# A transformer block in one kernel: reordering the halved first batch and the start of the second across four engines

**Trace summary.** How to read it: one execution, slowest core, us unless ns; L and a number is a source line. 1 busy time by engine, 2 the same in 40 slices (tenths; PEclk the granted TensorE clock), 3 DMA queues, 4 the chain that set the end, 5 groups by cost and what they waited for, 6 DMA issues and landing times.

```text
span 431.8 us, 7421 instructions
## 1 busy us (share of the span) xinstructions
PE 413.3 (96%) x2596; PEld 253.7 (59%) x2596; DVE 295.9 (69%) x692; ACT 207.4 (48%) x345; POOL 88.6 (21%) x114
## 2 busy tenths in 40 slices
PE   7889997689999999999999999999999999999997
PEld 4657886565456744585456744585456744574445
DVE  6798849767869586767869587767869584645112
ACT  4867365426833387126933387125933387114110
POOL 3683214030214002410223002410214001000000
PEclk9999999699999999999999999999999999999999
DMA  8501462105131232313241041313130040001001
GB/s 264 150 2 25 123 150 98 50 1 145 41 109 49 36 137 65 84 70 98 83 111 49 25 146 49 102 68 98 49 98 0 25 146 2 0 27 73 2 0 49
DMA packets 27565, 31.26 MB, mean 72 GB/s; under 512 B 8977, under 2 KB 23322, under 8 KB 27546
## 3 DMA queue, kind: packets, MB, share of 16 engines
q1 hardware_dynamic: 27522, 31.01, 24.1%
q10 hardware_dynamic: 24, 0.00, 0.0%
HBM read 22.55 MB, written 4.26 MB: 62 GB/s over the span
## 4 chain that ended last, share of the span: by engine, by line
PE 85%; DVE 6%; POOL 3%; ACT 3%; issue 2%; DVEq 0%; POOLq 0%; ACTq 0%
PE fbank L1532 56%; PE fbank L1556 11%; PE mbank L1505 6%; PE mbank L1400 4%; PE fbank L1465 3%; PE mbank L1516 2%; PE fbank L1488 1%; POOL w L471 1%; DVE xn L1030 1%; DVE square L973 1%; PE mbank L1434 1%; POOL x_biased L466 1%; DVE sum_xy L938 1%; POOL dist L479 1%; POOL rstd L445 1%
## 5 line engine op out<-in xcount | busy, mean ns | idle before, releaser
L1532 PE MATMUL fbank<-r,w 128*128 128x512 f16 x896 | 196.5, 379 | 0.0
L1532 PEld LDWEIGHTS fbank<-r,w 128*128 128x128 f16 x896 | 87.7, 98 | 103.1
L691 ACT ACTIVATE r<-fbank 128x512 f16<-128x512 f32 x112 | 65.9, 594 | 138.7 <-PE fbank L1532 138.7
L1087 DVE SCALAR_TENSOR_TENSOR r<-fbank,r 128x512 f16<-128x512 f32 x112 | 76.7, 689 | 56.1 <-ACT r L691 56.1
L1556 PE MATMUL fbank<-w,r 128*128 128x256 f16 x448 | 51.8, 273 | 0.0
L1532 PE MATMUL fbank<-h_t,w 128*128 128x512 f16 x224 | 49.5, 379 | 0.0
L479 POOL TENSOR_TENSOR dist<-dist,causal 128x128 f32<-128x128 f32 x28 | 13.0, 495 | 167.9 <-ACT dist L663 167.9
L1556 PEld LDWEIGHTS fbank<-w,r 128*128 128x128 f16 x448 | 43.8, 98 | 5.4 <-DVE r L1087 0.2
L657 ACT ACTIVATE square<-coords_wide,pos_neg 128x128 f32<-128x128 f32 (+3 forms) x56 | 36.6, 728 | 1.4 <-DMA coords_wide<-coords_dram 1.4
L1532 PEld LDWEIGHTS fbank<-h_t,w 128*128 128x128 f16 x224 | 21.9, 98 | 25.0
L1465 PE MATMUL fbank<-r,w 128*128 128x256 f16 x256 | 30.4, 277 | 0.8 <-DVE r L1068 0.7
(11 more groups left out here) (159 smaller groups left out, 466.6 us busy)
## 6 DMA issues: line engine op xcount, KB each, us to landing
coords_wide<-coords_dram SPq DMA_DIRECT2D x7, 768.0 KB, 4.7
x_keep<-L_attn_x_dram SPq DMA_DIRECT2D x8, 512.0 KB, 5.5
x_cur<-x_new SPq DMA_DIRECT2D x8, 512.0 KB, 2.9
out_dram<-y SPq DMA_DIRECT2D x15, 256.0 KB, 2.2
x_in<-L_attn_x_dram SPq DMA_DIRECT2D x7, 512.0 KB, 3.5
x_t<-L_attn_x_turned_dram SPq DMA_DIRECT2D x6, 512.0 KB, 3.5
norm_wide<-norms_dram SPq DMA_DIRECT2D x6, 512.0 KB, 4.6
k_bits<-L_ffn_k_dram SPq DMA_DIRECT2D x3, 512.0 KB, 7.1
```

Of the source, the lines that this page charges most:

```text
L691: nc.scalar.activation(r[:, 0, use % NF, :], fbank[use % FBANKS][:, :], ACT.Relu)\
L1087: nc.vector.scalar_tensor_tensor(out=r[:, 1, use % NF, :], in0=fbank[use % FBANKS][:, :], scalar=0.0, in1=r[:, 0, use % NF, :], op0=ALU.ma ...
L1532: last = nc.tensor.matmul(fbank[use % FBANKS][:, :], weights[:, k, m * P:(m + 1) * P], source[:, part, k, :], start=(k == 0 and part == 0) ...
```

**Starting point.**

- median of 3 runs: 437.32 us (433.51 to 437.39)
- profiled execution: 433.6 us, span 431.8 us
- busy in the span: TensorE 96%, VectorE 69%, ScalarE 48%, GpSimd 21%
- TensorE busy in 20 to 30 us: 7.64 us, granted clock 1.00
- TensorE busy in 70 to 80 us: 3.71 us, granted clock 0.79
- TensorE busy in 80 to 90 us: 10.00 us, granted clock 0.87
- TensorE busy in 90 to 100 us: 7.91 us, granted clock 1.00
- TensorE busy in 100 to 140 us: 40.00 us, granted clock 1.00

**Computes.**

```python
V = (x @ wv.T + bv).reshape(B, S, H, hd).transpose(0, 2, 1, 3)
pos = x @ w3d.T + b3d
dist = _pairwise_l2(pos)
scores = -dist[:, None, :, :] * scale
scores = jnp.where(causal[None, None], -jnp.inf, scores)
attn = jax.nn.softmax(scores, axis=-1)
out = jnp.einsum('bhqk,bhkd->bhqd', attn, V)
return out.transpose(0, 2, 1, 3).reshape(B, S, D) @ wo.T + bo
...
h = s0 * _conn_dense(k0, jnp.concatenate([x, -x], axis=-1))   # 512 x 1024, w = +1 or -1
h = s1 * _conn_dense(k1, jax.nn.relu(h) * 2)                  # 1024 x 1024
h = s2 * _conn_dense(k2, jax.nn.relu(h) * 2)                  # 1024 x 256
...
x = x + attention(_layernorm(x))
x = x + ffn(_layernorm(x))
```

**Change tried.** Only the order of work and the engine of some of it change; nothing is computed otherwise. On VectorE `z_squares` is cut in two: `z_differences` (four subtractions) now stands, for batch 1, behind the low parts of its values and ahead of the last hidden tile of the first half, and `z_squares` (the squaring) ahead of the second half's hidden tiles. Batch 1's positions are summed by TensorE into another bank before layer 1's fifth tile, and taken by VectorE after one residual instead of two. Batch 2's statistics (`ln1_stats(2)`, `ln1_var(2)`) go behind `first_h_lo(1)`, its `normalize1_t` behind two residuals of batch 1 and its `xn1_lo` behind four. GpSimd does batch 1's mask ahead of batch 2's centring. Of the eight tiles of `w1`, ScalarE makes three instead of one, one of them ahead of the first squares. TensorE makes the values of batch 2 around layer 1's last tile instead of behind it.

```diff
--- before.py
+++ after.py
@@ -518,26 +518,26 @@
             pool.wait_ge(k0_loaded, 16)
             pool.wait_ge(factors_made, 3)
             w0_minus_tile(1)
+            w1_tile(2)
             pool.wait_ge(consts_made, 1)
             first_mask(0)
             pool.wait_ge(keep_loaded, 16)
             pool.wait_ge(v_bias_made, 1)
             first_bias(0)
             pool.wait_ge(probs_done, 1)
-            for c in range(1, 5):
+            for c in range(4, 7):
                 w1_tile(c)
             rstd2_of_half(0)
             pool.wait_ge(xn2_done, HT)
-            for c in range(5, NF):
-                w1_tile(c)
+            w1_tile(7)
             first_mask(1)
             first_bias(1)
             rstd1_of(1)
             rstd2_of_half(1)
+            bias_x(1)
             rstd1_of(2)
-            bias_x(1)
+            mask(1)
             center(2)
-            mask(1)
             rstd2_of(1)
 
             def body(n, ahead):
@@ -586,11 +586,11 @@
                 nc.scalar.activation(v[:, 0, t, 0:D], banks[t][:, 0:D], ACT.Copy,
                                      scale=V_SCALE / (XN_SCALE * W_SCALE)).then_inc(v_hi_done, 1)
 
-            def first_squares(half):
+            def first_squares(half, axes=AXES):
 
                 act.wait_ge(pos_neg_done, half + 1)
-                for k, c in enumerate(AXES):
-
+                for c in axes:
+                    k = AXES.index(c)
                     act.wait_ge(coords_spread, half * COORDS + k + 1)
                     for kt, q, n in PIECES[half]:
                         at = piece_at(half, kt)
@@ -717,6 +717,7 @@
             act.wait_ge(k0_loaded, 16)
             act.wait_ge(factors_made, 3)
             w0_minus_tile(0)
+            w1_tile(0)
             act.wait_ge(powers_known, 1)
             first_squares(0)
             act.wait_ge(powers_known, 2)
@@ -725,17 +726,19 @@
                 act.wait_ge(wvo_summed, c + 1)
                 nc.scalar.activation(wvo[:, 0, c, 0:D], fbank[1 + c][:, 0:D], ACT.Copy, scale=factors[:, 0, 0:1])\
                     .then_inc(weights_hi_made, 1)
+            first_xn1_hi(1)
             first_distance(0)
-            first_xn1_hi(1)
             first_exponent(0)
             first_probs_high(0)
             v_hi(0, 0)
             v_hi(0, 1)
-            first_squares(1)
-            w1_tile(0)
+            first_squares(1, AXES[:2])
             v_hi(0, 2, late_v_banks)
             v_hi(0, 3, late_v_banks)
+            first_squares(1, AXES[2:])
+            w1_tile(1)
             first_h_hi(0)
+            w1_tile(3)
             for use in range(PAIRS):
                 first_relu_hi(0, use)
             first_distance(1)
@@ -753,9 +756,9 @@
 
             squares(1, 3)
             squares(1, 2)
+            squares(1, 1)
             first_relu_hi(1, 0)
             first_relu_hi(1, 1)
-            squares(1, 1)
             first_relu_hi(1, 2)
             first_relu_hi(1, 3)
             squares(1, 0)
@@ -766,10 +769,13 @@
             probs_high(1)
             first_relu_hi(1, PAIRS)
             xn1_hi(2)
-            for use in range(PAIRS + 1, 2 * PAIRS):
-                first_relu_hi(1, use)
-            for t in range(NT):
-                v_hi(2, t)
+            first_relu_hi(1, PAIRS + 1)
+            first_relu_hi(1, PAIRS + 2)
+            v_hi(2, 0)
+            v_hi(2, 1)
+            first_relu_hi(1, PAIRS + 3)
+            v_hi(2, 2)
+            v_hi(2, 3)
             h_hi(1)
 
             def body(n, attention, ahead):
@@ -920,7 +926,7 @@
                 dve.wait_ge(pos_summed, 3)
                 dve.wait_ge(squares_done, squares_before(1))
                 dve.wait_ge(first_z_squares_done, HT + NT)
-                positions(0, NT, mbank[0][:, 0:NT * COORDS].rearrange("p (t c) -> p t c", c=COORDS), bias_of(NT))
+                positions(0, NT, fbank[3][:, 0:NT * COORDS].rearrange("p (t c) -> p t c", c=COORDS), bias_of(NT))
 
             def positions_of(i, t, banks=2 * mbank):
                 dve.wait_ge(v_summed, i * NT + t + 1)
@@ -963,7 +969,7 @@
                                                in1=probs_hi[:, a:b], op0=ALU.mult, op1=ALU.subtract)\
                     .then_inc(probs_done, 1)
 
-            def z_squares(i):
+            def z_differences(i):
 
                 c = COORDS - 1
                 dve.wait_ge(coords_loaded, i * 16)
@@ -972,6 +978,10 @@
                 for kt in reversed(range(NT)):
                     nc.vector.tensor_scalar(square[:, c, ROW[kt]:ROW[kt] + SEQ - kt * P], coords_wide[:, kt * P:SEQ, c],
                                             pos_neg[:, kt, c:c + 1], None, ALU.add).then_inc(z_diff_done, 1)
+
+            def z_squares(i):
+
+                c = COORDS - 1
                 for h, (a, b) in enumerate(CHUNKS):
                     dve.wait_ge(z_diff_done, i * NT - (1 if h == 0 else 0))
                     nc.vector.tensor_tensor(square[:, c, a:b], square[:, c, a:b], square[:, c, a:b], ALU.mult)\
@@ -1208,8 +1218,8 @@
             first_positions(0)
             largest_of(1, wv_rows, wv_loaded)
             powers_of(0)
+            take_factors(0)
             first_sum_xy(0)
-            take_factors(0)
             first_sum_xyz(0)
             for c in range(ND):
 
@@ -1231,12 +1241,12 @@
                 residual(0, t)
                 ln2_stats(0, t)
             first_ln2_var(0)
-            w0_tile(1)
-            first_normalize2(0)
-            first_sum_xy(1)
-            first_h_lo(0)
             v_lo(0, 2, late_v_banks)
             v_lo(0, 3, late_v_banks)
+            first_normalize2(0)
+            w0_tile(1)
+            first_h_lo(0)
+            first_sum_xy(1)
             first_sum_xyz(1)
 
             dve.wait_ge(signs_made, 2)
@@ -1257,47 +1267,54 @@
             first_probs_low(1)
             first_relu_lo(0, PAIRS)
             second_xn1_lo()
-            for t in range(HT, NT):
+            softmax_factor(0, HT)
+            residual(0, HT)
+            ln2_stats(0, HT)
+            positions_of_second()
+            negate_pos(1)
+            for t in range(HT + 1, NT):
                 softmax_factor(0, t)
                 residual(0, t)
                 ln2_stats(0, t)
-            positions_of_second()
-            negate_pos(1)
             first_ln2_var(1)
             first_relu_lo(0, PAIRS + 1)
             first_normalize2(1)
-            ln1_stats(2)
-            ln1_var(2)
             first_relu_lo(0, PAIRS + 2)
             for t in range(NT):
                 v_lo(1, t)
+            z_differences(1)
             first_relu_lo(0, PAIRS + 3)
             first_h_lo(1)
+            ln1_stats(2)
+            ln1_var(2)
             first_finish(0)
+            z_squares(1)
 
             for use in range(PAIRS):
                 first_relu_lo(1, use)
-            z_squares(1)
             sums(1, 0)
             sums(1, 1)
-            normalize1_t(2)
             probs_low(1)
             first_relu_lo(1, PAIRS)
-            xn1_lo(2)
-            first_relu_lo(1, PAIRS + 1)
             for t in range(2):
                 softmax_factor(1, t)
                 residual(1, t)
                 ln2_stats(1, t)
-            first_relu_lo(1, PAIRS + 2)
+            normalize1_t(2)
+            first_relu_lo(1, PAIRS + 1)
             for t in range(2, NT):
                 softmax_factor(1, t)
                 residual(1, t)
                 ln2_stats(1, t)
             ln2_var(1)
+            xn1_lo(2)
+            first_relu_lo(1, PAIRS + 2)
+            for t in range(2):
+                v_lo(2, t)
+                positions_of(2, t)
             first_relu_lo(1, PAIRS + 3)
             normalize2(1)
-            for t in range(NT):
+            for t in range(2, NT):
                 v_lo(2, t)
                 positions_of(2, t)
             negate_pos(2)
@@ -1309,6 +1326,7 @@
                 for m in range(NF):
                     relu_lo(n, m)
                 if attention:
+                    z_differences(n + 1)
                     z_squares(n + 1)
                 relu_lo(n, NF)
                 if attention:
@@ -1672,10 +1690,9 @@
             pe.wait_ge(h_done, ND)
             for qt in range(HT, NT):
                 first_attend(qt)
+            pe.wait_ge(xn1_t_done, 2 * ND)
+            sum_positions(fbank[3], range(NT))
             first_layer1(0, 4)
-            pe.wait_ge(x1_done, HT + 1)
-            pe.wait_ge(xn1_t_done, 2 * ND)
-            sum_positions(mbank[0], range(NT))
             first_layer1(0, 5)
             pe.wait_ge(pos_done, 2 * NT)
             values(1, 0, D)
@@ -1701,13 +1718,13 @@
             attend(1, 2)
             attend(1, 3)
             first_layer1(1, 6)
-            first_layer1(1, 7)
             pe.wait_ge(x1_done, 2 * NT)
             values(2, 0)
             values(2, 1)
-            first_layer2(1, 0)
+            first_layer1(1, 7)
             values(2, 2)
             values(2, 3)
```

(1 more changed line is left out.)

**Estimate beforehand.** TensorE is busy almost without a break from 100 us, so only waits in the start count. About 4 + 1 + 0.75 us gained, 2 and 3 lost: 1 net, perhaps 1 to 2 of clock; 435.0 us, range 430.5 to 438.5.

**Outcome.** New time over old: 0.9879, so faster.

The changed kernel took 429.72 us (median of 6 runs, 428.75 to 430.71); the kernel before took 435.2 us (median of 6 runs, 433.51 to 437.39; three of them gave the 437.32 us of before). The ratio is 0.9879, with an interval of 0.9846 to 0.9913: faster by 1.2%. The profiled execution of the changed kernel took 429.83 us, with a span of 428.0 us.

A forecast was written before the change was run, and what follows sets the result against it.

The forecast's parts named there:

- 1 to 2 us of clock: TensorE's granted clock, seen falling behind the wait ahead of batch 1's attention: perhaps 1 to 2 us gained.
- the price of the differences in their new place: On VectorE, ahead of the first half's last hidden tile: not free there; 3.56 us is the only duration given.
- the landing of the coordinates: Batch 1's coordinates, which the moved differences need, were said to land near 54 us at best.
- hold the second layer: VectorE would hold the first half's last hidden tile, and the second layer behind it: about 2 us lost.
- the chain itself: VectorE's work ahead of batch 1's attention: without the differences, attention starts 3.5 to 4 us earlier.
- The early stretch: Near 25 us, VectorE's first moment and root freed of work beside them: first half starts about 1 us earlier.
- the wait of 0.75 us at batch 1's values: TensorE's wait at 52.44 us: moving the statistics pays back its 0.75 us.
- The cost at the other end: Batch 2's normalising behind two residuals: TensorE waits 4 to 5 us for batch 2's values, 3 us lost.

**Why the prediction was wrong.**

The prediction gave 435.0 us with a range of 430.5 to 438.5 and held "within 1%" the likeliest (0.61, against 0.31 for "faster by over 1%", which came). The kernel went from 435.2 to 429.72 us, 0.8 us below the range. The prediction set out from 437.32 us, the median of three runs; six gave 435.2, so most of the fall to 435.0 was only in that start. The saving that its terms add up to was 1 us, with perhaps 1 to 2 us of clock; the two profiles lie 3.8 us apart.

**The main cause** of the gain is that the z differences and squares of batch 1 (four subtractions and two squarings) no longer stand between the last hidden tile and the sums on VectorE. Before, the sums began at 70.06 us, 4.86 us behind the last hidden tile:

```profile
63.91 1.29 DVE L1068 SCALAR_TENSOR_TENSOR r<-fbank,r 128x512 f16<-128x512 f32 x2 [1.20 <-ACT r L646]
...
68.59 1.56 DVE L977 TENSOR_TENSOR square<-square 128x768 f32<-128x768 f32 x2
70.06 0.96 DVE L938 SCALAR_TENSOR_TENSOR sum_xy<-square 128x768 f32<-128x768 f32 x1
```

After, they began at 62.79 us, right behind it, and TensorE's wait ahead of batch 1's attention went from 6.29 to 1.29 us. Moved alone in the kernel before, with nothing else of the change, the differences and squares gave 430.5 us against 434.71, a ratio of 0.9915 (0.9883 to 0.9947), so 0.85% of the 1.21%. Put back alone in the changed kernel, they raised the time from 429.72 to 431.89 us (ratio to the kernel before 0.9946 instead of 0.9879, intervals apart). The differences and the squares were moved together in both; what each is worth alone no run shows.

**The step that failed** was the price of the differences in their new place. The prediction's only price for them is the row of the old place, 3.56 us. It put the landing of the coordinates near 54 us at best and had VectorE hold the second layer for about 2 us, which took away half of what the earlier attention gives. The differences started at 53.26 us with no wait for the coordinates, took 1.50 us, and the layer was not held: its 32 matmuls ran in 3.66 us, as before. At 3.56 us the last hidden tile would have been ready at 57.51 us (53.26 + 3.56 + 0.69); TensorE wants it behind 12 of the 32 matmuls, near 55.84 us (with the move alone those 12 took 1.47 us and the wait came there). So the old price would have cost about 1.7 us, an estimate from these rows, and is nearly all of the 2 us. The old row was not the price of the work alone. GpSimd's centring of batch 2 (65.27 to 67.92 us) ran beside it. With the centring made to wait for the differences, and nothing else touched, they took 1.49 us in the old place. The time did not fall by that, as said below. The trace of before held the true price: the same four instructions of the next batch, on the same line of VectorE's timeline, with no centring beside them:

```profile
107.22 1.47 DVE L973 TENSOR_SCALAR square<-coords_wide,pos_neg 128x128 f32<-128x128 f32 x4
```

The batch after that took 1.49 us.

By the Trainium skill, GPSIMD Engine Reference, section "Key points", GpSimd shares its SBUF interfaces with VectorE and contends with VectorE instructions in a two-port mode or with two inputs in SBUF. The runs agree that they contend: 1.49 us alone, 3.56 us beside the centring. The differences read one tensor each, and in which mode they ran no run shows.

**The second size that was off** was the chain itself. The prediction set 3.5 to 4 us for the differences leaving it, and nothing for the squares. From the start of the second half's first layer to the sums it was 10.61 us before (59.45 to 70.06) and 4.93 us after (57.86 to 62.79), so 5.7 us: the differences, the squares (which also moved ahead of the hidden tiles) and a wait of TensorE on VectorE of 0.69 us. That wait stayed in the kernel with the move alone and was gone with the differences put back, so it belongs to the other moves. With the 1.6 us by which that layer starts earlier, attention comes 7.33 us earlier; the prediction's terms made it 3.75.

**What was right.** The early stretch gave what was said: with GpSimd's weight tiles apart, VectorE's first moment took 0.16 us instead of 1.05, the root 0.72 instead of 1.69, and the first half's layers began 0.65 us earlier (28.95 instead of 29.60; about 1 was said), though no run made that move alone; the wait of 0.75 us at batch 1's values went, as forecast. The cost at the other end was right too: batch 2's normalising behind two residuals left TensorE waiting 4.26 us for batch 2's values (4 to 5 said). From attention's start to batch 1's own layers it took 19.72 us before and 23.26 after, 3.5 us given back (3 said): 2.75 us of it in longer waits (4.26 and 0.58 against 0.98 and 1.11 us), the rest in the clock. The clock, of which the prediction hoped for 1 to 2 us, gave nothing: it fell to 0.66 in the 10 us around the new wait, and 2.5 us went there against about 1.7 before. That the give-back sits in this wait was shown by moving the last tile of layer 1 ahead of batch 2's values again: wait 2.52 us, clock 1.00, and 426.94 us.

**Relief from contention is a part of the gain, and it overlaps with the move.** With the differences and squares put back in the changed kernel, the stretch from the second half's first layer to the sums was 7.80 us (57.77 to 65.57): of the 5.7 us, 2.1 go because the centring no longer runs beside the differences, 0.7 with TensorE's wait, and the last 2.9 with the move itself. But relief is worth something only where the centring finds idle time. Where it was only made to wait for the differences, it ran beside squares and sums instead and the time stayed (ratio 1.003, 0.9994 to 1.0066); with the move alone it met a sum too, which took 1.93 us instead of 0.96. In the changed kernel it falls, but for its last 0.2 us, into the 4.11 us in which VectorE waits for ScalarE.

**What stays open.** The profiles account for 3.8 us, the medians for 5.5. The profile of before is near that kernel's quickest run, and no second trace of that kernel shows where its usual run loses the other 1.7 us. Longer falls of the clock are a candidate that the runs bear out only in part: of the 20 later runs of that kernel, the 13 with a mean granted clock of 0.991 or 0.992 have a median of 433.88 us and the 7 with 0.984 or 0.988 one of 435.25, but the 13 alone spread from 432.54 to 436.05.

**What to carry to other kernels.**

The duration in a row is that of the work in its place, with its neighbours: before a piece is priced for a new place, look at the same line in other stretches, and at what ran beside it on the engine that can slow it (here GpSimd beside VectorE, 3.56 us instead of 1.49). Removing one overlap between such engines only helps if the work falls into time in which the other engine waits; otherwise it meets the next instruction. And follow a shortened chain to its next wait: here more than 3 of 7 us went back because TensorE's list asked for the next batch's values before there were any.

**What the runs showed of the hardware that was not expected.**

Both engines pay for the overlap, and in these traces it falls on single instructions. Beside the centring two of the four differences took as long as ever (0.30 and 0.56 us); the other two took 1.43 and 1.52 us instead of 0.39 and 0.50, each about as long as one centring instruction (1.30 and 1.38 us). Where the centring was made to wait for the differences, GpSimd paid first: VectorE's squares and first sum kept their times (1.56 and 0.96 us) while GpSimd's first centring instruction took 3.40 us; only then did two sums take 1.93 and 1.77 us instead of 0.96 and 0.69, and the two centring instructions took 5.36 us instead of 2.65.

What a fall of TensorE's clock costs did not go by the length of the wait ahead of it, in one trace each: 1.7 us behind a wait of 6.29 us in the kernel before, 2.5 us behind one of 4.26 us in the changed kernel. That wait was followed by matmuls at the lower level (1.2 GHz of 2.4); in the kernel with the differences put back the clock fell behind a wait of 4.12 us and not behind one of 3.18; behind one of 2.52 us it did not fall. The one kernel whose trace shows no fall of the clock at all (the last tile of layer 1 moved ahead) also repeats best: 426.90 to 427.06 us in 4 runs, against 432.54 to 437.71 us for 20 of the kernel before, on the same chip. The Trainium skill, TensorE: Matmul & The Clock Gate, Part 1, says of a kernel's start that what runs at the lower clock varies between runs of one kernel. The runs here agree for the whole kernel: the mean granted clock of the 20 runs of before lies between 0.984 and 0.992.
